# Masking the exponentials of a causal attention with a GpSimd select on the finished tile

### What does this kernel compute?

```python
def attn0(x, Wq, Wk, Wv, Wo):            # B, T, D = 4, 512, 256; 16 heads
    q, k, v = heads(x @ Wq.T), heads(x @ Wk.T), heads(x @ Wv.T)
    att = einsum('bhtd,bhsd->bhts', q, k) / sqrt(16)
    att = att + triu(neg, k=1)           # causal mask
    z = einsum('bhts,bhsd->bhtd', softmax(att), v)
    return z.transpose(0, 2, 1, 3).reshape(B, T, D) @ Wo.T

x = x + attn0(layernorm(x), ...)
x = x + ternary_ffn(layernorm(x), ...)   # weights rounded to -1, 0, 1 times mean(|W|)
x = x + attn1(layernorm(x), ...)
x = x + experts(layernorm(x), ...)
```

### Which lines change?

The mask of the scoreT products goes from TensorE to GpSimd: the second matmul is dropped, the exponential is taken of the unmasked block, and a GpSimd `affine_select` then writes zeros over the masked half of the diagonal block of both heads; the value product waits for it (`cut_done`). GpSimd's preparation of the three ternary weights moves into the same loop, ahead of the selects of blocks (1, 0), (2, 0) and (4, 0) of the first batch. The score products keep their mask matmul; the row maximum is stored with its sign and negated in the two small VectorE operations behind it.

```diff
+PT_SLOTS = 3
+BELOW_AT = (("scoreT", 1, 0), ("scoreT", 2, 0), ("scoreT", 4, 0))
@@ GpSimd
-                for k in range(3):
-                    pool.wait_ge(abs_summed, k + 1)
...
+            def split_ternary(k):
+                pool.wait_ge(abs_summed, k + 1)
+                pool.partition_all_reduce(abstot[:, k:k + 1], abssum[:, k:k + 1], P,
+                                          bass.bass_isa.ReduceOp.add).then_inc(scale_step, 1)
...
+                pool.tensor_scalar(below[:, k % 2], stage[:, (UP + k) % 2], tnhalf[:, k:k + 1], 1.0,
+                                   ALU.is_lt, ALU.mult).then_inc(below_done, 1)
@@
+            def cut(b, first):
+                for event in ORDER:
+                    kind, p, u = event
+                    if kind != "scoreT":
+                        continue
+                    n = TJ * p + u
+                    if first and event in BELOW_AT:
+                        split_ternary(BELOW_AT.index(event))
+                    pool.wait_ge(exp_done, b * 32 + n + 1)
+                    at = slice(n % PT_SLOTS, n % PT_SLOTS + 1)
+                    pool.tensor_tensor(cut_fence[:, at], epsc[:, 0:1], epsc[:, 0:1], ALU.add)
+                    block = pt[:, n % PT_SLOTS, :, 0:P]
+                    pool.affine_select(out=block, in_=block, compare_op=ALU.is_ge, fill=0.0, base=0,
+                                       pattern=[[0, 2], [1, P]], channel_multiplier=-1).then_inc(cut_done, 1)
+                if first:
+                    pool.tensor_tensor(tsgd[:], tscale[:, 1:2], tscale[:, 2:3], ALU.mult).then_inc(ternary, 1)
@@
             prepare_weights()
+            cut(0, True)
             pool.wait_ge(bias_loaded, 64)
             with pool.Fori(0, B - 1) as b:
                 rest(b, True)
+                cut(b + 1, False)
@@ VectorE
-                        dve.tensor_reduce(negm[:, p % 2, u], ps[:, 2 * s:2 * s + 2, 0:P * (u + 1)], X, ALU.max,
-                                          negate=True).then_inc(max_done, 1)
+                        dve.tensor_reduce(rowmax[:, p % 2, u], ps[:, 2 * s:2 * s + 2, 0:P * (u + 1)], X,
+                                          ALU.max).then_inc(max_done, 1)
...
-                            dve.tensor_copy(aux, negm[:, p % 2]).then_inc(m_part, 1)
+                            dve.tensor_scalar(aux, rowmax[:, p % 2], -1.0, None, ALU.mult).then_inc(m_part, 1)
...
-                            dve.tensor_tensor(qkt[:, :, 2 * p:2 * p + 2, AUX + 1], negm[:, p % 2],
-                                              aux.bitcast(F32), ALU.subtract).then_inc(m_ready, 1)
+                            dve.scalar_tensor_tensor(qkt[:, :, 2 * p:2 * p + 2, AUX + 1], rowmax[:, p % 2], -1.0,
+                                                     aux.bitcast(F32), ALU.mult, ALU.subtract).then_inc(m_ready, 1)
@@ TensorE
-                                pe.matmul(ps[:, 2 * s + h, 0:w], keys[:, p % 4, P * u:P * (u + 1)],
-                                          q2[:, p % 2, P * u:T], start=True, stop=False)
-                                mm = pe.matmul(ps[:, 2 * s + h, 0:P], identb[:], mask_k[:],
-                                               start=False, stop=True)
+                                mm = pe.matmul(ps[:, 2 * s + h, 0:w], keys[:, p % 4, P * u:P * (u + 1)],
+                                               q2[:, p % 2, P * u:T], start=True, stop=True)
...
-                        pe.wait_ge(exp_done, b * 32 + n + 1)
+                        pe.wait_ge(cut_done, b * 32 + n + 1)
```

More of the change, by code:

```diff
@@ L205, in layers @@
         mask_q = sb("mask_q", [P, P], BF16)
-        mask_k = sb("mask_k", [P, P], BF16)
+        cut_fence = sb("cut_fence", [P, PT_SLOTS])
         epsc = sb("epsc", [P, TJ])
@@ L218, in layers @@
         qv = sb("qv", [P, 4 * T], F32R)
-        pt = sb("pt", [P, 3, 2, T])
+        pt = sb("pt", [P, PT_SLOTS, 2, T])
         ot = sb("ot", [P, 2, T])
@@ L227, in layers @@
         rstd = sb("rstd", [P, 2, TJ])
-        negm = sb("negm", [P, 2, TJ, 2])
+        rowmax = sb("rowmax", [P, 2, TJ, 2])
         zinv = sb("zinv", [P, TJ, 4])
@@ L297, in layers @@
         exp_done = sem("exp_done")
+        cut_done = sem("cut_done")
         pv_done = sem("pv_done")
@@ L337, in layers @@
         elog_done = sem("elog_done")
-        N_CONSTS = 13
+        N_CONSTS = 12
         block = ctx.enter_context(nc.Block())
@@ L411, in _ @@
             pool.memset(mask_q[:], 0.0).then_inc(const_zero, 1)
-            pool.memset(mask_k[:], 0.0).then_inc(const_zero, 1)
             pool.memset(epsc[:], EPS).then_inc(consts, 1)
             pool.memset(halfc[:], -0.5).then_inc(consts, 1)
-            pool.wait_ge(const_zero, 4)
+            pool.wait_ge(const_zero, 3)
             for m in (ident, identb):
@@ L421, in _ @@
                                pattern=[[-1, P]], channel_multiplier=1).then_inc(consts, 1)
-            pool.affine_select(out=mask_k[:], in_=mask_k[:], compare_op=ALU.is_ge, fill=NEG, base=0,
-                               pattern=[[1, P]], channel_multiplier=-1).then_inc(consts, 1)
             pool.wait_ge(consts, 2)
@@ L427, in _ @@
             pool.memset(vh[:, :, :, HD + 1:32], 0.0).then_inc(consts, 1)
+            pool.wait_ge(consts, 7)
+            pool.memset(ka[P // 2:P, :, :].bitcast(F32), 0.0).then_inc(consts, 1)
             pool.wait_ge(consts, 8)
-            pool.memset(ka[P // 2:P, :, :].bitcast(F32), 0.0).then_inc(consts, 1)
+            pool.memset(kb[0:P // 2, :, :].bitcast(F32), 0.0).then_inc(consts, 1)
             pool.wait_ge(consts, 9)
-            pool.memset(kb[0:P // 2, :, :].bitcast(F32), 0.0).then_inc(consts, 1)
-            pool.wait_ge(consts, 10)
             pool.memset(score[:, :, NE:LOGIT_PAD], NEG).then_inc(consts, 1)
@@ L466, in prepare_weights @@
-                pool.tensor_tensor(tsgd[:], tscale[:, 1:2], tscale[:, 2:3], ALU.mult).then_inc(ternary, 1)
+            def split_ternary(k):
+                pool.wait_ge(abs_summed, k + 1)
+                pool.partition_all_reduce(abstot[:, k:k + 1], abssum[:, k:k + 1], P,
+                                          bass.bass_isa.ReduceOp.add).then_inc(scale_step, 1)
+                pool.wait_ge(scale_step, 4 * k + 1)
+                pool.tensor_scalar(tscale[:, k:k + 1], abstot[:, k:k + 1], 1.0 / (FF * D), TEPS,
+                                   ALU.mult, ALU.add).then_inc(scale_step, 1)
+                pool.wait_ge(scale_step, 4 * k + 2)
+                pool.tensor_scalar(thalf[:, k:k + 1], tscale[:, k:k + 1], 0.5, 0.0,
+                                   ALU.mult, ALU.add).then_inc(scale_step, 1)
+                pool.tensor_scalar(tnhalf[:, k:k + 1], tscale[:, k:k + 1], -0.5, 0.0,
+                                   ALU.mult, ALU.add).then_inc(scale_step, 1)
+                pool.wait_ge(scale_step, 4 * k + 4)
+                if k == 2:
+                    pool.wait_ge(split_end, 5)
+                pool.tensor_scalar(below[:, k % 2], stage[:, (UP + k) % 2], tnhalf[:, k:k + 1], 1.0,
+                                   ALU.is_lt, ALU.mult).then_inc(below_done, 1)
@@ L817, in attention @@
                         act.wait_ge(scored_t, b * 32 + n + 1)
-                        if n >= 3:
-                            act.wait_ge(pv_done, b * 32 + n - 2)
-                        act.activation(pt[:, n % 3, :, 0:w], ps[:, 2 * s:2 * s + 2, 0:w], ACT.Exp,
+                        if n >= PT_SLOTS:
+                            act.wait_ge(pv_done, b * 32 + n - PT_SLOTS + 1)
+                        act.activation(pt[:, n % PT_SLOTS, :, 0:w], ps[:, 2 * s:2 * s + 2, 0:w], ACT.Exp,
                                        scale=0.25).then_inc(exp_done, 1)
@@ L1033, in attention @@
                             if kind == "score":
-                                w, d = P * (u + 1), P * u
+                                w = P * (u + 1)
                                 pe.matmul(ps[:, 2 * s + h, 0:w], q1[:, p % 2, P * u:P * (u + 1)],
                                           keys[:, p % 4, 0:w], start=True, stop=False)
-                                mm = pe.matmul(ps[:, 2 * s + h, d:d + P], identb[:], mask_q[:],
-                                               start=False, stop=True)
+                                mm = pe.matmul(ps[:, 2 * s + h, P * u:w], identb[:], mask_q[:], start=False, stop=True)
                             else:
                                 w = T - P * u
-                                pe.matmul(ps[:, 2 * s + h, 0:w], keys[:, p % 4, P * u:P * (u + 1)],
-                                          q2[:, p % 2, P * u:T], start=True, stop=False)
-                                mm = pe.matmul(ps[:, 2 * s + h, 0:P], identb[:], mask_k[:],
-                                               start=False, stop=True)
+                                mm = pe.matmul(ps[:, 2 * s + h, 0:w], keys[:, p % 4, P * u:P * (u + 1)],
+                                               q2[:, p % 2, P * u:T], start=True, stop=True)
```

(2 more changed lines are left out.)

### What does the profiler show before the change?

How to read it: one execution, slowest core, us unless ns; L and a number is a source line. 1 busy time by engine, 2 the same in 40 slices (tenths; PEclk the granted TensorE clock), 3 DMA queues, 4 the chain that set the end, 5 groups by cost and what they waited for, 6 DMA issues and landing times. The chain is left out here.

```text
span 1104.4 us, 15673 instructions
## 1 busy us (share of the span) xinstructions
PE 1000.9 (91%) x5480; PEld 758.9 (69%) x5480; DVE 562.6 (51%) x1133; ACT 490.8 (44%) x809; POOL 302.0 (27%) x281
## 2 busy tenths in 40 slices
PE   5888898899798998888997896989999999999997
PEld 4654687554686664777554784868888888888885
DVE  4575456652466653465653354334444544544544
ACT  3553345454344454444544342334444444444442
POOL 7053141000331000321000402433444433444431
PEclk9898899999899999899999986999999999999999
DMA  4110000100101000101001011563222333222302
GB/s 135 42 40 1 20 1 20 39 1 1 34 1 36 22 1 9 26 1 58 1 1 14 1 58 57 90 161 125 65 77 67 104 104 102 61 80 71 104 1 77
DMA packets 26102, 52.71 MB, mean 48 GB/s; under 512 B 1920, under 2 KB 20992, under 8 KB 22720
## 3 DMA queue, kind: packets, MB, share of 16 engines
q1 hardware_dynamic: 24704, 46.30, 14.4%
q10 hardware_dynamic: 1344, 5.64, 2.1%
HBM read 42.10 MB, written 5.64 MB: 43 GB/s over the span
## 5 line engine op out<-in xcount | busy, mean ns | idle before, releaser
L1315 POOL TENSOR_TENSOR ys<-y,ys 128x512 fp32r<-128x512 f32 x96 | 124.6, 1298 | 239.1 <-ACT ys L1354 239.1
L1440 PE MATMUL ps<-xt,w_odd 128*128 128x512 f32 x576 | 143.8, 399 | 5.0 <-DVE y L1400 5.0
L582 DVE TENSOR_REDUCE negm<-ps 128x2 f32<-128x256 f32 (+3 forms) x128 | 104.3, 822 | 77.4 <-PE ps L1037 76.5
L1440 PE MATMUL ps<-xt,big 128*128 128x512 f32 x576 | 142.1, 397 | 0.7 <-PEq L177 0.7
L1440 PEld LDWEIGHTS ps<-xt,w_odd 128*128 128x128 f32 x576 | 109.1, 190 | 31.7 <-DVE y L1400 5.4
L1440 PEld LDWEIGHTS ps<-xt,big 128*128 128x128 f32 x576 | 110.2, 191 | 25.7 <-issue 1.0
L1394 DVE TENSOR_TENSOR gate<-ps,h 128x512 f32<-128x512 f32 x88 | 60.9, 692 | 123.6 <-ACT h L1342 123.6
L820 ACT ACTIVATE pt<-ps 128x1024 f32<-128x1024 f32 (+3 forms) x128 | 89.2, 703 | 69.0 <-PE ps L1043 68.7
L403 POOL TENSOR_TENSOR vareps<-mv,epsc 128x2 f32<-128x2 f32 x32 | 7.0, 218 | 347.9 <-DVE mv L520 347.9
L1400 DVE TENSOR_TENSOR y<-routing,act_h 128x512 f32<-128x512 f32 x88 | 64.9, 738 | 72.7 <-ACT act_h L1344 64.2
L1354 ACT ACTIVATE ys<-y 128x512 fp32r<-128x512 f32 x96 | 60.9, 634 | 90.6 <-DVE y L1400 84.3
(11 more groups left out here) (179 smaller groups left out, 1810.0 us busy)
## 6 DMA issues: line engine op xcount, KB each, us to landing
routing<-routing_kept SPq DMA_DIRECT2D x22, 1024.0 KB
wstage<-w_in SPq DMA_DIRECT2D x36, 256.0 KB, 3.0
xt<-xt ACTq DMA_DIRECT2D x4, 1024.0 KB, 4.7
xin<-x_in SPq DMA_DIRECT2D x4, 512.0 KB, 4.3
x_kept<-xres SPq DMA_DIRECT2D x4, 512.0 KB, 2.9
x<-x_kept SPq DMA_DIRECT2D x1, 2048.0 KB, 27.5
out<-x SPq DMA_DIRECT2D x4, 512.0 KB, 3.5
stage<-wqkv_in SPq DMA_DIRECT2D x2, 768.0 KB, 4.7
```

What stands on the lines that cost most here:

```text
L582: dve.tensor_reduce(negm[:, p % 2, u], ps[:, 2 * s:2 * s + 2, 0:P * (u + 1)], X, ALU.max, negate=True).then_inc(max_done, 1)
L1315: pool.tensor_tensor(ys[:, n % 4, 1], y[:, n % 2], ys[:, n % 4, 0].bitcast(F32), ALU.subtract)\
L1440: mm = pe.matmul(ps[:, 3 * r + k], w13s[slot][:, l, k, kh, P * s:P * (s + 1)], xt4[:, 2 * KH * c + KH * q + kh], start=i == 0, stop=i == l ...
```

### How long did it take before?

| | before |
|---|---|
| median of 3 runs | 1105.41 us (1103.58 to 1106.61) |
| span of the profiled execution | 1104.4 us |
| PE busy, share of the span | 1000.9 us, 91% |
| DVE, ACT, POOL busy | 562.6, 490.8, 302.0 us |
| PE busy in 31 to 108 us (first batch's attention) | 67.96 of 77.00 us, granted clock 0.93 |
| PE busy in 223 to 230 us (later batch's attention) | 7.00 of 7.00 us, granted clock 1.00 |
| PE MATMUL ps<-mask_k,identb (L1043) | x256, 30 to 600 us |

### What happened to the run time?

Slower: a run takes 4.7% more time than it did.

The changed kernel takes 1157.8 us (median of 4 runs, 1156.91 to 1159.36) against 1106.01 us for the kernel before in the same runs: a ratio of 1.0473, 95% interval 1.0453 to 1.0493. It is slower by 52 us.

What follows compares the result with a forecast made beforehand. TensorE was taken as the bound in the later batches' attention. Masks -22, selects +22 and +6, preparations +36, overlap -6, clock +3 sum to +39 us: 1144, called 1143 us, range 1124 to 1159 us.

Steps and rivals of the forecast that it cites:

- its largest term: First batch: ternary preparations ahead of three selects on GpSimd stall the value product about 12 us, three times: +36 us.
- The masks: Attention on TensorE: 256 mask matmuls of 128 columns removed, 0.085 us taken for each: -22 us.
- The selects: Between exponential and value product: 0.7 us at the last of 32 pairs, +22 us; first value products without scores left, +6 us.
- 6 us back for overlap: First batch: of some 9 us of TensorE's idle time in that stretch that can be absorbed, 6 us taken back.
- 3 us for a lower clock: First batch: matmuls at a lower granted clock after the stalls, +3 us.

### Why was the prediction right, and which of its terms were mis-sized?

The prediction said slower, 1143 us within 1124 to 1159; 1157.8 us were measured. Its mechanism holds, but its largest term was too small: the first batch's attention grew by 61.2 us where some 35 us were forecast (36 - 6 + 3 for the preparations, and 1.5 for selects less masks). That the time still lies within the range is luck: 9.7 us were gained outside the attentions, which the prediction did not foresee, and without them it would have been about 1167 us.

The main cause of the loss is the order of GpSimd's program in the first batch. Three preparations of ternary weights stand ahead of selects that the value products wait for, and that attention grew from 88.8 to 150.0 us, by 61.2 us. With the preparations left out and all selects kept it took 91.9 us, so 58.1 of the 61.2 us go with the preparations; the other 3.1 us are what selects for masks cost there, less what the preparations had cost the kernel before beside the pairs, which was not measured by itself. With the first batch alone put back as before the kernel took 1106.23 us, ratio 1.0012. Leaving out either the preparations or the selects there takes the loss away; no run kept both in another order.

The mis-sized term: the prediction took a preparation as 15.6 us, from the start of the all-reduce to the end of the compare, and so a stall of 12 us, 36 us for three. Measured are 21.0, 21.8 and 21.0 us. The step that failed is the start: the prediction counted from the all-reduce's own start, and left out the 5.6 to 6.0 us of idle time in front of it. In the kernel before the first all-reduce waited for ScalarE anyway, which covered this time; the other two show it. With that time in it the prediction's own working, length and select less the 4.1 us until the value product is due, gives about 18 us a stall; measured are 17.8, 18.6 and 16.4 us, 52.8 us for the three, not 36. Replacing only the all-reduce by a copy took 40.6 us off the first attention: two thirds of the loss go with the all-reduce, an operation that shows 0.40 us, and the idle time on both sides of it.

The masks: 22 us in all were forecast, 5.5 per batch. With the mask left out of the kernel before each later attention fell by 5.4 us, and the kernel by 22 us (1081.93 against 1103.98). Right for the later batches. The agreement of the whole is partly luck: by the profiled spans the first attention fell by only 2.2 us, and 6.1 us came from outside the attentions.

The selects: 0.7 us at the last value product of a pair, and the first ones of the last two pairs, were forecast, 7 us a batch. Measured are 0.68 us from exponential to value product, and 6.0 us a batch (79.2 against 73.2 us without mask and without select). Right; masks and selects cancel, +0.6 us a batch.

The prediction took 6 us back for overlap and added 3 us for a lower clock. The clock cost more: the same 441 matmuls of the first attention took 81.6 us at a mean granted clock of 0.75, and 74.6 us at 0.91 with the preparations left out, 7.0 us more; in the 6 us behind a stall the granted clock was 0.50 to 0.59. The three stalls and the slower matmuls come to 59.8 us and the preparations cost 58.1, so about 2 us were taken back, not 6.

Not foreseen: 9.7 us gained outside the attentions. Some 6 us of them are a wait of TensorE at the start of two rounds of the batch loop, up to 3.2 us each, for nothing that the profile shows; the changed kernel doesn't have it, it came back with the first batch put back, and its cause stays open.

### What carries over to other kernels?

Before an engine that had slack gets work on the critical path, read the rest of its queue: a chain that was free as long as nobody waited for the engine becomes a stall as soon as one of its instructions is waited for, however short that one is. Time such a chain from the end of the instruction before it to the start of the next one, not by its rows: the costliest part can be idle time with no row of its own. Taking work off a bound engine is worth only what the new handoff leaves of it; here 5.4 us a batch were taken off TensorE and 6.0 us of waiting came back.

### What did the runs show of the hardware?

An all-reduce over partitions on GpSimd between ordinary instructions cost 13 to 14 us here, for 0.40 us of its own: 5.6 to 6.0 us idle ahead of it and 6.7 to 7.6 us behind it, each right after a MODIFY_POOL_CONFIG, in all three uses. The Trainium skill, GPSIMD Engine Reference, section "Instruction dispatch", says that the first call of a freshly loaded kernel pays a load of about 6 us that shows as no instruction. The idle time of 5.6 to 6.0 us ahead of the all-reduce agrees, and it stood ahead of each of the three uses; the 6.7 to 7.6 us behind it, on the way back to ordinary instructions, come on top here and are the larger part.

A GpSimd addition on 128x1 elements, 0.19 us elsewhere, took 2.35 us beside a VectorE operation with two SBUF inputs and ended 0.05 us behind it (changed kernel, GpSimd and then VectorE):

```profile
117.11 2.35 POOL L503 TENSOR_TENSOR cut_fence<-epsc 128x1 f32<-128x1 f32 x1 [0.80 <-ACT pt L836]
```
```profile
117.06 2.35 DVE L612 SCALAR_TENSOR_TENSOR tgate<-stage,thalf,below 128x2048 fp32r<-128x2048 f32 x1
```

The Trainium skill, GPSIMD Engine Reference, section "Specifications", lists contention of GpSimd with VectorE instructions that have two SBUF inputs; these rows agree.
